# Summing VectorE's second block in SBUF and giving its PSUM banks to a third product buffer

## The diff under test

`acc1`, the running sum of block 1, becomes an SBUF tensor, and a third tile `mm2` takes its two banks. `plan_psum` deals the groups out to three tiles, so each group waits for the reader of the group three places earlier, no longer two. No engine's list of work changes. The taps of block 1 then read `h` and `acc1` in SBUF and write SBUF, and ScalarE reads `acc1` from there in `expert_out`.

```diff
 PRODS = 3
+BUFFERS = 3
...
-    return {g: (n % 2, order[n - 2] if n >= 2 else None) for n, g in enumerate(order)}
+    return {g: (n % BUFFERS, order[n - BUFFERS] if n >= BUFFERS else None) for n, g in enumerate(order)}
...
-        acc = [ctx.enter_context(nc.psum_tensor(f"acc{s}", [P, ROWS, W], F32)) for s in range(2)]
-        mm = [ctx.enter_context(nc.psum_tensor(f"mm{s}", [P, PX], F32)) for s in range(2)]
+        acc = [ctx.enter_context(nc.psum_tensor("acc0", [P, ROWS, W], F32)), sb("acc1", [ROWS, W])]
+        mm = [ctx.enter_context(nc.psum_tensor(f"mm{s}", [P, PX], F32)) for s in range(BUFFERS)]
```

## The computation

```python
h = silu(dwconv3(x_s, sw_dw) * sbn1_s + sbn1_b)
out_s = silu(conv1x1(h, sw_pw) * sbn2_s + sbn2_b)
gate = top2(softmax(silu(mean(x_d) @ rw1.T + rb1) @ rw2.T + rb2))  # 2 of 4 experts per image
def expert(we, s1, b1, wd, s2, b2, wp, s3, b3):
    h = silu(conv1x1(x_d, we) * s1 + b1)      # 128 -> 256 channels
    h = silu(dwconv3(h, wd) * s2 + b2)
    return conv1x1(h, wp) * s3 + b3 + x_d     # 256 -> 128 channels
out_d = einsum('ebchw,be->bchw', [expert(e) for e in experts], gate)
out = conv1x1(concat(out_s, out_d), pw) * bn_s + bn_b + x
```

## Baseline

| | |
|---|---|
| time, median of 3 | 1772.0 us (1770.83 to 1772.24) |
| profiled execution | 1772.22 us, span 1770.4 us |
| TensorE matmuls (PE) | 1716.8 us busy, 97% |
| VectorE (DVE) | 1570.5 us, 89% |
| ScalarE (ACT) | 1568.1 us, 89% |
| GpSimd (POOL) | 1309.7 us, 74% |
| chain that ended last | PE 93%, DVE 2%, ACT 2% |

### Its profile

The page is one execution under the profiler, slowest core; times in us unless marked ns, Lnnn a source line. Parts: engine busy times, 40 slices in busy tenths (PEclk is TensorE's granted clock), DMA queues, the critical chain, the costliest instruction groups (busy, mean ns, idle before and its releaser), DMA issues.

```text
span 1770.4 us, 33482 instructions
## 1 busy us (share of the span) xinstructions
PE 1716.8 (97%) x11684; PEld 781.5 (44%) x11684; DVE 1570.5 (89%) x1460; ACT 1568.1 (89%) x1890; POOL 1309.7 (74%) x1028
## 2 busy tenths in 40 slices
PE   3799999999999999999999999999999999999997
PEld 1344444444444444444444444444444444444443
DVE  1799989999999999999989899999989989899995
ACT  4999999989999999989999999999999999888972
POOL 1878777777777778777777777778777787777772
PEclk9999999999999999999999999999999999999999
DMA  6756867767676776867667676776767668666552
GB/s 212 237 202 205 251 222 232 228 224 233 222 240 222 238 226 213 252 216 243 221 220 242 219 241 217 243 223 218 243 221 241 221 216 245 199 222 203 186 179 107
DMA packets 207672, 391.47 MB, mean 221 GB/s; under 512 B 23056, under 2 KB 154128, under 8 KB 199312
## 3 DMA queue, kind: packets, MB, share of 16 engines
q1 hardware_dynamic: 207504, 389.32, 68.6%
HBM read 185.80 MB, written 67.11 MB: 143 GB/s over the span
## 4 chain that ended last, share of the span: by engine, by line
PE 93%; DVE 2%; ACT 2%; issue 1%; DMA 1%; POOL 0%; SPq 0%; DVEq 0%; ACTq 0%; POOLq 0%
PE mm L915 25%; PE mm L903 25%; PE mm L837 24%; PE mm L851 13%; PE mm L875 6%; DVE acc L765 2%; DMA x_sum<-x 1%; ACT prod L630 1%; ACT h L603 0%; DMA sel<-experts 0%; PE mm L933 0%; PE mm L924 0%; ACT h L653 0%; DVE x_d L791 0%; ACT x_sum L572 0%
## 5 line engine op out<-in xcount | busy, mean ns | idle before, releaser
L446 POOL TENSOR_TENSOR part_sum<-part_sum,prod 128x1008 f32<-128x1008 f32 (+3 forms) x512 | 1191.0, 2326 | 384.9 <-ACT prod L630 359.4
L765 DVE SCALAR_TENSOR_TENSOR acc<-h,sel,acc 128x1008 f32<-128x1008 f32 (+3 forms) x1024 | 1248.4, 1259 | 17.0 <-ACT h L603 7.0
L630 ACT ACTIVATE prod<-h,sel 128x1008 f32<-128x1008 f32 (+3 forms) x512 | 569.2, 1126 | 0.0
L837 PE MATMUL mm<-x_d,sel 128*128 128x512 f32 x1024 | 485.4, 598 | 21.0 <-DMA sel<-experts 11.8
L903 PE MATMUL mm<-h,proj_w 128*128 128x512 f32 x1024 | 458.2, 600 | 4.1 <-ACT h L653 3.0
L837 PEld LDWEIGHTS mm<-x_d,sel 128*128 128x128 f32 x1024 | 195.7, 192 | 268.4 <-issue 211.9
L603 ACT ACTIVATE h<-mm,sel 128x1024 f32<-128x1024 f32 x192 | 231.0, 1203 | 84.0 <-PE mm L837 83.9
L903 PEld LDWEIGHTS mm<-h,proj_w 128*128 128x128 f32 x1024 | 189.8, 190 | 235.4 <-issue 232.8
L915 PE MATMUL mm<-out_s,pw_s 128*128 128x512 f32 x512 | 248.2, 607 | 6.6 <-ACT out_s L679 4.2
L915 PE MATMUL mm<-out_d,pw_s 128*128 128x512 f32 x512 | 241.4, 594 | 0.0
L653 ACT ACTIVATE h<-acc,sel 128x1024 f32<-128x1024 f32 x128 | 153.9, 1202 | 13.9 <-DVE acc L765 13.9
(11 more groups left out here) (65 smaller groups left out, 867.0 us busy)
## 6 DMA issues: line engine op xcount, KB each, us to landing
x_slot<-xs SPq DMA_DIRECT2D x64, 1056.0 KB, 5.6
h_slot<-h_rows SPq DMA_DIRECT2D x512, 132.0 KB, 2.6
x_sum<-x SPq DMA_DIRECT2D x64, 512.0 KB, 6.8
x_d<-x SPq DMA_DIRECT2D x64, 512.0 KB, 4.3
h<-conv_out SPq DMA_DIRECT2D x256, 128.0 KB, 2.5
h2s<-sconv_out SPq DMA_DIRECT2D x256, 128.0 KB, 2.0
x_res<-x SPq DMA_DIRECT2D x64, 512.0 KB, 3.8
out<-x_res SPq DMA_DIRECT2D x64, 512.0 KB, 3.0
```

Of the source, the lines that this page charges most:

```text
L446: nc.gpsimd.tensor_tensor(total, total, prod[:, (n - 1) % PRODS, rows, x0:x1], ALU.add).then_inc(pool_add, 1)
L630: nc.scalar.activation(dst[:, r0 - ROWS * c:r1 - ROWS * c, x0:x1], h[:, POOL_BLOCK, r0 + dy:r1 + dy, x0 + dx:x1 + dx], ACT.Copy, scale=wei ...
L765: nc.vector.scalar_tensor_tensor(dst, src, w, dst, ALU.mult, ALU.add).then_inc(dve_tap[b], 1)
L837: mmul = nc.tensor.matmul(ps[:, HALF * n:HALF * (n + 1)], weights(par, b // 2, X_EXP + P * (b % 2), P), x_d[:, par, ROWS * c + ROWS // 2 * ...
```

## Forecast, written ahead of the run

The prediction took TensorE to bound the kernel before, at 26.80 us per step. Exclusion would make the step 31 us, 4.2 us more, or 64 x 4.2 = 270 us: 2040 us, range 1910 to 2150 us.

## Timing with the edit

The kernel now needs 27.8% more time.

The changed kernel takes 2264.57 us (median of 5 runs, 2262.83 to 2266.37) against 1772.0 us: a ratio of 1.278, 95% interval 1.276 to 1.280. That is 493 us more, and above the range of the forecast (1910 to 2150 us). The profiled execution took 2266.37 us, with a span of 2264.5 us.

A forecast was written before the change was run, and what follows sets the result against it.

The forecast's parts named there:

- TensorE bounds the kernel before, and waits for VectorE after the change: Matmuls busy throughout the 26.80 us step before; afterwards TensorE waits for VectorE and ScalarE in each step.
- the two engines shut each other out for the length of an instruction: Likeliest case: block 1's taps, reading both large operands from SBUF, and GpSimd's 2.35 us adds exclude each other.
- the term for the length of the new step: Step at least GpSimd's 20.93 us plus 11.4 us of block 1's taps, 32.4 us; taken as 31 us.
- the shading: Step lowered from 32.4 to 31 us: taps perhaps shorter in SBUF, not all GpSimd's span excluding, partly offset by waits.
- The third buffer: Removes weight loads' waits for ScalarE to empty a tile, 95.6 us, mostly under matmuls; true gain 10 to 25 us.
- The other side: SBUF reads don't collide, taps keep 1.27 us, third buffer removes small waits: 1752 us; chance of faster 0.07.

## Review

### Why the prediction was wrong

The kernel went from 1772.0 to 2264.6 us. The main cause is the one that was forecast, at nearly twice its size: VectorE's taps of block 1, whose two large inputs now both lie in SBUF, and GpSimd's adds, which read SBUF, run only one after the other. With two product tiles and both inputs in SBUF the kernel took 2375.4 us (one run); with one of the two inputs put in PSUM, and the sum still written to SBUF, it took 1775.2 us. With three tiles and both inputs in SBUF, GpSimd's adds cut to one row brought 2264.6 us down to 1767.5 us. Take away either side of the collision and practically the whole loss goes.

- **That TensorE bounds the kernel before, and waits for VectorE after the change: right.** TensorE was busy throughout the step; after the change it is busy for 83% of the span and waits 317.8 us for VectorE's sum of the projection. The new bound is VectorE, at 96%; the forecast had set the new step by GpSimd's time.
- **That the two engines shut each other out for the length of an instruction: right.** The longest tap is a tap plus a whole add (3.46 us), the longest add an add plus a whole tap (3.46 us). The Trainium skill, SBUF — State Buffer, section "Who interferes with whom", states this for a VectorE instruction with two SBUF inputs against a GpSimd instruction that reads SBUF, and states that one SBUF input outside the two-port modes doesn't contend. By these runs the trace agrees on both: 512 taps with one SBUF input took at most 1.28 us.
- **The size: here the prediction failed, in the term for the length of the new step.** It added GpSimd's 20.93 us and the 11.4 us of block 1's taps to 32.4 us per step and shaded that to 31 us, 4.2 us over the step of before or 270 us in all. Measured were 493 us, 7.7 us per step. Unshaded, the sum would have given 1772 + 64 x (32.4 - 26.8) = 2130 us, still 134 us short, so the shading isn't the main miss: the sum was made on the wrong engine. If the two exclude each other it is a lower bound, reached only where GpSimd always has work at hand, and GpSimd idles for 646 us here (2264.5 - 1618.3). VectorE sets the step instead. It works through a fixed list and had only 2.6 us to spare in a step (26.80 - 24.22); each of its nine colliding instructions waits for what is left of an add, and the rest of its list comes after it. The mean of all sixteen taps rose by 1803 - 1259 = 544 ns. Block 0's stay at 1.26 us in the kernels that part the two blocks, so it is 1.09 us for each of the eight of block 1, a little under half of an add of 2.35 us; the first tap rose by 0.99 us. Together 8 x 1.09 + 0.99 = 9.7 us of waits per step, on top of VectorE's own 24.5 us (1570.5 / 64) and 1.4 us of remaining idle time (87.7 / 64): 35.6 us, times 64 is 2278 us, within 1% of the span. This adds up VectorE's time and is no independent check; it shows which term was too small. That the first tap, which has one large input, was counted among the colliding ones was luck: no reason was given for it.
- **That the length of the other engine's instruction sets the wait was shown** by cutting each add in two, at the same work: 2003.7 us, with the longest tap at 2.35 us. That is where the sum on GpSimd's side lies: its busy 1309.7 us before plus block 1's taps undisturbed, 645.0 + 48.3 us with the adds cut to one row, make 2003 us. In that kernel GpSimd is the bound, busy for 93% of the span, which is the case for which the sum holds. That the two agree so closely may be chance, as GpSimd still idles 139 us there.
- **The third buffer, priced at 10 to 25 us: too high in the undisturbed kernel, and too low in the disturbed one.** With the adds cut to one row, three tiles against two gave 1767.5 against 1771.4 us, that is 3.9 us, though the 95.6 us that TensorE's weight loads waited for readers of PSUM fell to 2.6 us: those waits lay almost wholly under running matmuls. With the collision in place, two tiles took 2375.4 us (one run) and three 2264.6 us, so the third gives back 111 us. The forecast saw that TensorE would wait for VectorE, but not that a third tile moves these waits to a less harmful place: with two tiles VectorE idles 233.0 us, with three 87.7 us.
- **The other side, that reads of SBUF don't collide (1752 us): refuted** by the taps' own durations.
- **A lower clock isn't the main cause.** TensorE's granted clock was 0.905 in the mean, against 0.995 before. Windows of the changed kernel around one of TensorE's idle stretches (us; busy of PE, PEld, DVE, ACT and POOL; clock; DMA share and GB/s):

```profile
1157.00:1163.00 6.00, 2.02 (x5) 0.57 (x3) 6.00 (x5) 2.42 (x3) 5.76 (x5) 0.94 0.55 182
1163.00:1167.00 4.00, 3.81 (x5) 1.75 (x6) 3.96 (x5) 1.51 (x2) 2.43 (x8) 0.50 0.35 120
1167.00:1171.00 4.00, 4.00 (x8) 1.58 (x8) 2.66 (x3) 3.91 (x4) 3.02 (x2) 0.73 0.00 0
1171.00:1179.00 8.00, 8.00 (x79) 3.69 (x78) 7.27 (x6) 4.68 (x8) 6.42 (x3) 1.00 0.50 176
```

TensorE sat idle for 4.18 us up to 1163.19 us, waiting for `out_d`; in the window from 1163 us its clock was at 1.2 GHz (0.50), and from 1171 us at 2.4 GHz again. In this stretch the lower clock follows the wait. It can't have cost much: VectorE, the bound, waited for final products 26.4 us in all (24.0 and 2.4 us), less than the 102.2 us of before (78.8 and 23.4 us), and with the adds cut to one row the clock is 0.997.

What stays open is how much of GpSimd's idle time could be had back by another order. Putting three of ScalarE's products ahead of its wait for block 1's sum gave 2253.4 us, but left GpSimd's wait for products at 533.7 us, so it settles nothing on that.

### What to carry to other kernels

Before an accumulator of VectorE goes from PSUM to SBUF, look at what GpSimd reads at that time: with the second input in SBUF, each instruction of one engine waited for the other's here, and the wait showed as a longer instruction, not as a wait. Price it on the engine with a fixed list and the least slack, at roughly half of the other's instruction for each colliding one, hold that against the sum of the excluding times, and take the larger. This estimate is read off the two kernels here, with whole and with halved adds, and was tested on no other. Where such a pair can't be avoided, shorter instructions on the other engine made the waits shorter (2264.6 to 2003.7 us); a waiting time that lies under running matmuls, 95.6 us here, may be worth only 3.9 us.

### What the runs showed of the hardware that wasn't expected

- The first tap of block 1, a multiplication by a scalar with one large input, was faster in SBUF, and collided as well where an add was under way: 1287 ns with its output in PSUM, 753 ns in the median from SBUF to SBUF where GpSimd had little to do, and 2865 ns in the median in the changed kernel. The Trainium skill, VectorE: DVE Perf Modes, section "Mode 2×_2P — use both read ports for one tensor", states that a float32 `tensor_scalar` from SBUF to SBUF reads through both ports and so at twice the rate; the durations agree in kind, 1287 ns being 1.7 times 753. Two first taps of the changed kernel and the adds beside them (start and us, from VectorE's and GpSimd's timelines):

```profile
1167.72 0.75 DVE L757 TENSOR_SCALAR acc<-h,sel 128x1024 f32<-128x1024 f32 x1
1167.83 8.60 POOL L447 TENSOR_TENSOR part_sum<-part_sum,prod 128x1008 f32<-128x1008 f32 x3 [1.67 <-ACT prod L631]
...
1201.65 2.87 DVE L757 TENSOR_SCALAR acc<-h,sel 128x1024 f32<-128x1024 f32 x1
1201.63 7.60 POOL L447 TENSOR_TENSOR part_sum<-part_sum,prod 128x1008 f32<-128x1008 f32 x3 [4.32 <-ACT prod L631]
```

The tap that began 0.11 us ahead of the add took 0.75 us; the one that began 0.02 us after it took 2.87 us.
- Tiny operations of GpSimd wait too. One from the groups by shape of the changed kernel, and the same one in the kernel before:

```profile
L459 POOL TENSOR_TENSOR gate_all<-gate_terms 128x4 f32<-128x4 f32 x16 | 17.9, 1121 | 0.1
...
L458 POOL TENSOR_TENSOR gate_all<-gate_terms 128x4 f32<-128x4 f32 x16 | 3.3, 205 | 0.1
```

Four elements per partition took 1121 ns, against 205 ns before. Others of the same shape stayed at 202 ns (`rank` from `above`).
